# First attention of a two-layer kernel: rotation of k moved from GpSimd to VectorE, k handled ahead of q, a split normalisation and a shorter quantiser

## The chip, the cores and the metric

One core of one Trainium2 chip. The metric is the device time of one execution in microseconds (us). Engines: TensorE (PE in the profile; PEld is its weight load), VectorE (DVE), ScalarE (ACT), GpSimd (POOL), SyncE (SP), whose queue issues the DMAs.

## The reference, cut to what matters

Input x is 8 batches of 512 rows by 128 columns, float32. Two layers, each an attention plus a feed-forward part on the same normalised rows. The change is in the first layer only:

```
x = x + attn0(xn) + ffn0(xn)                       # xn = layernorm(x)
attn0: q, k = rms_norm(q), rms_norm(k)             # 16 heads of 8 columns
       q, k = rotary(q), rotary(k)                 # [x1*c + x2*s, -x1*s + x2*c]
       y = causal(q1, k1, v) - lambda*causal(q2, k2, v);  return y @ Wproj.T
ffn0:  per block of 32: scale = max|x| / 7.5; each value to the nearest point of the
       fp6 grid (step 1/8 below 2, 1/4 below 4, 1/2 above; a tie goes to the lower);
       return dequantised(xn) @ dequantised(W).T + bias
```

The second layer (another attention, and six levels of windowed attention and feed-forward) follows and is untouched.

## The kernel before, in words

The program has stages that run one after the other: the first attention (lines 253 to 792, the span's first 398 us), the attention of the second layer, and the long part after it. One list, `steps` (line 283), gives the order of the first stage: a step is (b, j, k), batch b, group j of four heads (four groups in a batch), k the head in it. Each engine's program walks the same list and issues its share of each step, and semaphores tie them together. Steps with b = -2 and -1 are the prologue, which prepares batches 0 and 1.

In a step TensorE does the scores of one head (L380, L381), the sums over values of the group before (L392), and then one item out of the work around them. That work shares one bank of PSUM, bank 7; `claim` (line 361) makes each new writer of it wait until the last reader has done.

- **Preparation of batch n = b+2** during batch b: transposes of x (step (0,0), L400, copied out by ScalarE, L499), four products with the weights of q, k, v (steps (0,2), (0,3), (1,0), (1,2); L414, copied out by VectorE, L667 and L668), squares by ScalarE (L527) at step (1,3), then `normal(n)` on VectorE at the same step: a sum (L545), a scaling (L547), a root by three Newton rounds (`rsqrt`, L111 to L115: one operation, then three of three) and the product (L550). GpSimd's `rotated(n, 0)` and `rotated(n, 1)` rotate q, then k: two operations of 256 columns (L732, L733) and two of 512 (L734, L735) each. TensorE transposes the rotated q at step (3,0) and k at (3,2) (`FT`, L461), VectorE copies each out (L685), and GpSimd's `parts` splits each into three bfloat16 terms (L743, L746). SyncE writes the terms to DRAM (`written`) and reads each group back as rows for the scores (`packed`, L329), two groups ahead. For batch 1 the transposes are at steps (0,0) and (0,2) of batch 0.
- **The quantiser** of batch b: 17 operations on VectorE (L233 to L249), one at the end of each of the 16 steps, the rest at the last. The weights (128 columns) go through the same 17 operations in the prologue.
- **Outputs of a group** (`outputs`, at k = 1, two groups later): ScalarE copies the sums (L485), TensorE transposes them (L406), VectorE divides (L557, L562; L564 and L565 for the second half of the heads).
- **The end of batch b-1** during batch b: transposes of y (step (1,3), L433) and of the quantised rows (step (2,0), L439), copied by ScalarE (L522, L532), the projections (step (2,3), L449 and L450), and on VectorE the bias (L673) and the residual (L676).

So in the five batches b = 1 to 5 all of this is present; batch 0 has no end of a batch before it, batches 6 and 7 prepare nothing.

The lines that order VectorE at step (1,3) and TensorE's transposes:

```
669                        if in_prep(b) and (j, k) == (1, 3):
670                            normal(n)
457                            m, a = FT[b, j, k]
458                            pe.wait_ge(s_ro, 2 * m + a + 1)
459                            claim(s_fe, 2 * m + a + 1)
```

Of the kernel before, what the change touches and what calls it, by code (L numbers as in the profile page):

```python
# [11 lines left out]
ALU = mybir.AluOpType  # L12
# [72 lines left out]
def program(nc, x, consts, wqkv0, wproj0, wff0, rows0, wqkv1, wo1, wqkv, wo, qkscale, w1, w2, cols, b2, out):  # L85
    with ExitStack() as outer:
# [111 lines left out]
        with ExitStack() as ctx:  # L198
# [26 lines left out]
            def quant_steps(src, dst, nblk):  # L225

                n = nblk * 32
                v, a, bb = qa[:, 0:n], qb[:, 0:n], qc[:, 0:n]
                blk = lambda t: t.rearrange("p (n k) -> p n k", k=32)
                sc, rs = qs[:, 0, 0:nblk], qs[:, 1, 0:nblk]  # L230
                wide = lambda t: t.unsqueeze(2).to_broadcast([P, nblk, 32])
                e = nc.vector
                yield lambda: e.tensor_reduce(sc, blk(src), AX.X, ALU.max, apply_absolute_value=True)  # L233
                yield lambda: e.tensor_scalar(sc, sc, 1.0 / 7.5, 1e-30, ALU.mult, ALU.max)
                yield lambda: e.reciprocal(rs, sc)
                yield lambda: e.tensor_tensor(blk(v), blk(src), wide(rs), ALU.mult)
                yield lambda: e.tensor_tensor(a, v, v, ALU.mult)
                yield lambda: e.tensor_scalar(bb, a, 16.0, 0.25, ALU.is_ge, ALU.mult)
                yield lambda: e.tensor_scalar(a, a, 4.0, 0.125, ALU.is_ge, ALU.mult)
                yield lambda: e.scalar_tensor_tensor(out=a, in0=a, scalar=0.125, in1=bb, op0=ALU.add, op1=ALU.add)  # L240
                yield lambda: e.tensor_scalar(bb.bitcast(I32), a.bitcast(I32), -1.0, float(0x7F000000), ALU.mult, ALU.add)
                yield lambda: e.tensor_tensor(v, v, bb, ALU.mult)
                yield lambda: e.tensor_scalar(v, v, -0.5, None, ALU.add)
                yield lambda: e.tensor_scalar(bb, v, MAGIC, None, ALU.add)
                yield lambda: e.tensor_scalar(bb, bb, -MAGIC, None, ALU.add)
                yield lambda: e.tensor_tensor(v, bb, v, ALU.is_lt)
                yield lambda: e.tensor_tensor(v, v, bb, ALU.add)
                yield lambda: e.tensor_tensor(v, v, a, ALU.mult)
                yield lambda: e.tensor_tensor(blk(dst), blk(v), wide(sc), ALU.mult)  # L249

            NQ = 17

            with ExitStack() as c2:
# [4 lines left out]
                s_sq, s_rd, s_qn, s_ro = sem("squares"), sem("squares_summed"), sem("qk_normal"), sem("qk_rotated")  # L258
                s_ft, s_fe, s_rq, s_rk = sem("qk_transposed"), sem("qkT_sbuf"), sem("q_parts"), sem("k_parts")
# [24 lines left out]
                FT = {(b, 3, 2 * a): (b + 2, a) for b in range(-2, B - 2) if b != -1 for a in range(2)}  # L284
                EARLY = {(-2, 0): 1, (-2, 1): 1, (-1, 0): 2, (-1, 1): 2, (-2, 2): 6}
                SQUARES = [(-2, 1), (-1, 0), (-1, 1)]
                FT.update({(0, 0, a): (1, a) for a in range(2)})
# [11 lines left out]
                def _(sp):  # L299
# [58 lines left out]
                def _(pe):  # L358
# [8 lines left out]
                    for b, j, k in steps:  # L367
# [88 lines left out]
                        if (b, j, k) in FT:  # L456
                            m, a = FT[b, j, k]
                            pe.wait_ge(s_ro, 2 * m + a + 1)
                            claim(s_fe, 2 * m + a + 1)
                            for i in range(NT):  # L460
                                ins = pe.transpose(PS[:, 7, cols_(i)], qks[:, m % 2, i, a * D:(a + 1) * D], ident)  # L461
                            ins.then_inc(s_ft, 1)

                @block.scalar
                def _(act):
# [8 lines left out]
                    for b, j, k in steps:  # L474
# [6 lines left out]
                        if k == 0 and 0 <= t - 2 < GROUPS:  # L481
                            act.wait_ge(s_pv, NT * (t - 1))
                            if t >= 3:
                                act.wait_ge(s_og, t - 2)
                            act.activation(OT[:, :], PS[:, 6, :], ACT.Copy).then_inc(s_oe, 1)  # L485
                        if 0 <= t < GROUPS:
# [41 lines left out]
                        if done(b) and (j, k) == (2, 0):  # L528
                            act.wait_ge(s_dt, b)
                            if b >= 2:  # L530
                                act.wait_ge(s_wo, b - 1)
                            act.activation(xdT[:, :], PS[:, 7, :], ACT.Copy).then_inc(s_de, 1)  # L532

                @block.vector
                def _(dve):
# [7 lines left out]
                    def normal(n):  # L543
# [4 lines left out]
                        rsqrt(link, rms[:, 1, :, :], rms[:, 0, :, :], rms[:, 2, :, :])  # L548
                        q4 = qks[:, n % 2].rearrange("p t (h e) -> p t h e", e=HD)
                        dve.tensor_tensor(q4, q4, rms[:, 1, :, :].unsqueeze(3).to_broadcast([P, NT, 2 * H, HD]), ALU.mult).then_inc(s_qn, 1)  # L550

# [99 lines left out]
                    for b, j, k in steps:  # L651
# [17 lines left out]
                        if in_prep(b) and (j, k) == (1, 3):  # L669
                            normal(n)  # L670
# [9 lines left out]
                        if (b, j, k) in FT:  # L680
                            m, a = FT[b, j, k]
                            dve.wait_ge(s_ft, 2 * m + a + 1)
# [27 lines left out]
                        if 0 <= b < B:  # L710
                            next(work, None)
                            if j == 3 and k == 3:
                                for _ in work:
                                    pass

                @block.gpsimd
                def _(pool):
# [7 lines left out]
                    def rotated(n, a):  # L725
# [10 lines left out]
                        pool.wait_ge(s_ro, 2 * n + a + 1)  # L736

                    def parts(n, a, rest, to, ready, sent):
                        pool.wait_ge(s_fe, 2 * n + a + 1)
# [37 lines left out]
                    for n in range(B):  # L777
# [1184 lines left out]
```

## Time and profile before

| what | value |
|---|---|
| median of 3 runs | 4308.8 us (4302.24 to 4313.85) |
| the profiled execution's own time | 4308.45 us |
| its span, first to last instruction | 4306.6 us |
| busy in the span: PE, DVE, POOL, ACT | 4052.7, 3353.2, 2620.8, 2358.7 us |
| mean granted clock of TensorE | 0.983 of full |
| first scores of the stage (L380) | 63.56 us |
| last operation of the stage on VectorE (L676) | starts at 397.07 us |

The span leaves out 1.85 us of the execution's own time. Times in the timeline count from the span's start. A row of the timeline gives start, duration, engine, line, operation, result<-operands and count; in brackets is the idle time of the engine before it and what ended it. Durations of GpSimd are rough.

### The profile page before, as it was taken

How to read it: one execution, taken by the hardware profiler on the slowest of the kernel's cores; microseconds unless marked ns; L12 is line 12 of the kernel's file. 1: busy time of each engine (PE TensorE's matmuls, PEld its weight loads, DVE VectorE, ACT ScalarE, POOL GpSimd, SP SyncE). 2: the span in 40 equal slices, each digit the busy share in tenths (PEclk: the TensorE clock that was granted, in tenths of full speed). 3: DMA queues.
4: the chain of work that ended last, by engine and by line, in shares of the span. 5: the costliest groups of instructions: out<-in, count | busy, mean ns of one | idle time of the engine just before them, and what ended most of it. 6: DMA issues, size and time to landing. Idle time of an engine off the chain costs nothing. (4 is left out here: it accounts for less than half of the span.)

```text
span 4306.6 us, 164017 instructions
## 1 busy us (share of the span) xinstructions
PE 4052.7 (94%) x68417; PEld 2645.7 (61%) x68417; DVE 3353.2 (78%) x5648; ACT 2358.7 (55%) x3366; POOL 2620.8 (61%) x3609
## 2 busy tenths in 40 slices
PE   4988999989999999999999999999999999999998
PEld 2554333357776577765776666767667676667665
DVE  7786888868787778886888777887778877777786
ACT  3654777745555455554555545555445555455553
POOL 5552111157875477773878737787457875477772
PEclk9998999999999999999999999999999999999999
DMA  2323111123332133321333213333123322133330
GB/s 76 86 80 79 53 53 59 51 63 78 78 83 66 50 78 80 82 65 47 80 83 78 75 32 87 81 77 78 51 64 83 77 78 72 39 76 81 80 77 21
DMA packets 216795, 298.57 MB, mean 69 GB/s; under 512 B 44241, under 2 KB 110801, under 8 KB 215377
## 3 DMA queue, kind: packets, MB, share of 16 engines
q1 hardware_dynamic: 216144, 288.46, 25.4%
q8 instruction: 583, 9.55, 0.9%
q14 instruction: 68, 0.55, 0.0%
HBM read 58.13 MB, written 14.68 MB: 17 GB/s over the span
## 5 line engine op out<-in xcount | busy, mean ns | idle before, releaser
L1657 ACT ACTIVATE ls_r<-PS 128x1024 f32<-128x1024 f32 x192 | 196.7, 1024 | 741.0 <-PE PS L1471 714.7
L1802 DVE TENSOR_TENSOR ls_a<-PS,TC 128x1024 f32<-128x1024 f32 x384 | 467.8, 1220 | 66.2 <-ACT ls_r L1657 63.6
L1812 DVE TENSOR_REDUCE ls_ss<-ls_r 128x16 f32<-128x1024 f32 x384 | 465.9, 1215 | 64.1 <-ACT ls_r L1690 64.1
L1324 POOL TENSOR_TENSOR ls_a<-ls_a,ls_q 128x1024 f32<-128x1024 f32 x192 | 453.8, 2364 | 97.0 <-DVE ls_q L1807 97.0
L1807 DVE TENSOR_TENSOR ls_q<-PS,TS 128x512 f32<-128x512 f32 x768 | 491.6, 682 | 0.0
L1347 POOL TENSOR_TENSOR ls_a<-ls_a,ls_q 128x1024 f32<-128x1024 f32 x192 | 457.0, 2380 | 2.6 <-DVE ls_a L1802 2.6
L1571 PE MATMUL PS<-WO,ls_r 128*128 128x128 f32 x3072 | 400.3, 284 | 0.5 <-ACT ls_r L1700 0.5
L1690 ACT ACTIVATE ls_r<-PS 128x1024 f32<-128x1024 f32 x186 | 190.9, 1026 | 375.6 <-PE PS L1538 375.6
L1344 POOL TENSOR_TENSOR ls_a<-ls_a,ls_rn 128x1024 f32<-128x1024 f32 x192 | 365.3, 1903 | 29.2 <-DVE ls_rn L1881 14.6
L1538 PE MATMUL PS<-WQ,ls_xsT 128*128 128x512 f32 x744 | 380.2, 635 | 0.0
L1571 PEld LDWEIGHTS PS<-WO,ls_r 128*128 128x128 f32 x3072 | 364.6, 195 | 18.2 <-ACT ls_r L1700 1.9
L1349 POOL TENSOR_TENSOR ls_a<-ls_a,ls_rn 128x1024 f32<-128x1024 f32 x192 | 365.6, 1904 | 15.0
L1471 PE MATMUL PS<-WQ,ls_xsT 128*128 128x512 f32 x744 | 367.3, 616 | 2.2 <-DVE XL L1833 1.4
L1481 PE MATMUL PS<-WQ,ls_xsT 128*128 128x512 f32 x744 | 349.6, 592 | 0.0
L1067 DVE TENSOR_REDUCE mxs<-PS 128x2 f32<-128x1024 f32 x256 | 306.0, 1221 | 46.4 <-PE PS L921 44.1
L1002 ACT ACTIVATE PT<-PS 128x512 f32<-128x512 f32 x512 | 282.0, 599 | 108.9 <-PE PS L930 102.7
L1531 PE MATMUL PS<-ls_vb,ls_q 64*32 64x65 f32 x24576 | 286.6, 226 | 34.1 <-issue 28.0
L1455 PE MATMUL PS<-ls_kT,ls_qT 64*32 64x64 f32 x24576 | 318.0, 225 | 0.0
L1819 DVE TENSOR_REDUCE ls_mx<-PS 128x8 f32<-128x512 f32 x384 | 263.4, 686 | 65.2 <-PE PS L1455 60.9
L1455 PEld LDWEIGHTS PS<-ls_kT,ls_qT 64*32 64x32 f32 x24576 | 280.3, 105 | 50.0 <-issue 43.4
L1848 DVE RECIPROCAL ls_rc<-PS 128x14 f32<-128x14 f32 x192 | 47.2, 246 | 335.5 <-PE PS L1531 335.5
L1531 PEld LDWEIGHTS PS<-ls_vb,ls_q 64*32 64x32 f32 x24576 | 259.7, 105 | 72.2 <-issue 71.9
(271 smaller groups left out, 8489.2 us busy)
## 6 DMA issues: line engine op xcount, KB each, us to landing
ls_vb<-ls_vt SPq DMA_DIRECT2D x1152, 130.0 KB
ls_vb<-ls_vt SPq DMA_DIRECT2D x672, 65.0 KB
QT<-scratch SPq DMA_DIRECT2D x576, 32.0 KB
KT<-scratch SPq DMA_DIRECT2D x576, 32.0 KB
scratch<-WQ SPq DMA_DIRECT2D x96, 128.0 KB, 1.9
ls_xs<-XL SPq DMA_DIRECT2D x42, 256.0 KB, 3.2
WQ<-wqkv SPq DMA_DIRECT2D x6, 1536.0 KB, 6.4
ls_vb<-ls_vz SPq DMA_DIRECT2D x96, 65.0 KB
```

Of the source, the lines that this page charges most:

```text
L1324: pool.tensor_tensor(a4[:, 1], a4[:, 1], b4[:, 1], ALU.add).then_inc(s_ck, 1)
L1344: pool.tensor_tensor(a4[:, 1], a4[:, 1], scale(1), ALU.mult).then_inc(s_nk, 1)
L1347: pool.tensor_tensor(a4[:, 0], a4[:, 0], b4[:, 0], ALU.add).then_inc(s_cq, 1)
L1349: pool.tensor_tensor(a4[:, 0], a4[:, 0], scale(0), ALU.mult).then_inc(s_nq, 1)
L1455: ins = pe.matmul(banks(S_BANK[a])[WIN * w:WIN * w + WIN, i * 2 * WIN:(i + 1) * 2 * WIN], qT[r, i, WIN * w:WIN * w + WIN], kT[r, i, k0:k0 ...
L1471: ins = pe.matmul(banks(K_BANK + c), rows, WQ[:, INNER + c * 512:INNER + c * 512 + 512], start=True, stop=True)
L1531: ins = pe.matmul(o[WIN * w:WIN * w + WIN, at:at + DH + 1], PRT[r, i * P + WIN * w:i * P + WIN * w + WIN], VB[q][r, w, i, :], start=True, ...
L1538: ins = pe.matmul(banks(Q_BANK + c), rows, WQ[:, c * 512:c * 512 + 512], start=True, stop=True)
L1571: ins = pe.matmul(banks(W_BANK)[:, 0:D], YT[:, i * P:i * P + P], WO[:, i, :], start=(i == 0), stop=(i == INNER // P - 1))
L1802: nc.vector.tensor_tensor(v4(A[fq])[:, a], src, tab, ALU.mult).then_inc(done, 1)
L1807: ins = nc.vector.tensor_tensor(v4(SW)[:, a, :, lo:lo + h2], src[:, :, hi:hi + h2], TS[:, ft, a, lo:lo + h2].unsqueeze(1).to_broadcast([P, ...
L1812: nc.vector.tensor_reduce(ss[:, fq, a * H:a * H + H], v4(SQ)[:, a], AX.X, ALU.add).then_inc(done, 1)
```

## The change

1. VectorE rotates k itself, in `normal`, straight after L550, with the four operations that GpSimd had for it, and counts it on a new semaphore `s_rr`; GpSimd rotates only q.
2. k is transposed, split, written and (for group 0) packed first, q second.
3. `normal` becomes a generator: for b >= 0 its first part (sum, scaling, first Newton round) stays at step (1,3), and the rest (two rounds, the product, the rotation of k) comes at step (2,1), behind `outputs`. In the prologue both parts run at once.
4. The quantiser has 12 operations in place of 17, and none is issued at the steps of group 2, so it ends with the last step.
5. ScalarE copies the transposed quantised rows (L532) ahead of the exponential of step (2,0), not behind it.

```diff
-                yield lambda: e.tensor_tensor(a, v, v, ALU.mult)
...
-                yield lambda: e.tensor_tensor(v, v, a, ALU.mult)
+                yield lambda: e.tensor_scalar(a.bitcast(I32), v.bitcast(I32), 0x7F800000, None, ALU.bitwise_and)
+                yield lambda: e.tensor_scalar(a, a, 1.0, 0.125, ALU.max, ALU.mult)
+                yield lambda: e.scalar_tensor_tensor(out=bb, in0=a, scalar=MAGIC, in1=v, op0=ALU.mult, op1=ALU.add)
+                yield lambda: e.scalar_tensor_tensor(out=bb, in0=a, scalar=-MAGIC, in1=bb, op0=ALU.mult, op1=ALU.add)
+                yield lambda: e.scalar_tensor_tensor(out=v, in0=a, scalar=MAGIC + 1.0, in1=v, op0=ALU.mult, op1=ALU.add)
+                yield lambda: e.scalar_tensor_tensor(out=v, in0=a, scalar=-MAGIC - 1.0, in1=v, op0=ALU.mult, op1=ALU.add)
+                yield lambda: e.tensor_tensor(v, v, bb, ALU.min)
...
-                        for op, parts, ready, sent in ((0, QP, s_rq, s_wq), (1, KP, s_rk, s_wk)):
+                        for op, parts, ready, sent in ((1, KP, s_rk, s_wk), (0, QP, s_rq, s_wq)):
...
-                    for op in range(2):
+                    for op in (1, 0):
...
-                            m, a = FT[b, j, k]
-                            pe.wait_ge(s_ro, 2 * m + a + 1)
-                            claim(s_fe, 2 * m + a + 1)
+                            m, i = FT[b, j, k]
+                            a = 1 - i
+                            pe.wait_ge((s_ro, s_rr)[a], m + 1)
+                            claim(s_fe, 2 * m + i + 1)
...
                             if n:
-                                act.wait_ge(s_ro, 2 * n)
+                                act.wait_ge(s_ro, n)
+                                act.wait_ge(s_rr, n)
...
+                        for i in range(3):
+                            if i == 1:
+                                yield
+                            link(dve.tensor_tensor(z, y, y, ALU.mult))
+                            link(dve.scalar_tensor_tensor(out=z, in0=z, scalar=-0.5, in1=v, op0=ALU.mult, op1=ALU.mult))
+                            link(dve.scalar_tensor_tensor(out=y, in0=z, scalar=1.5, in1=y, op0=ALU.add, op1=ALU.mult))
...
+                        link(dve.tensor_tensor(a4[:, :, :, 0:half], k4[:, :, :, half:HD], wide(rot[:, 1, :, 0:half], half), ALU.mult))
+                        link(dve.tensor_tensor(a4[:, :, :, half:HD], k4[:, :, :, 0:half], wide(rot[:, 1, :, half:HD], half), ALU.mult))
+                        link(dve.tensor_tensor(k4, k4, wide(rot[:, 0, :, :], HD), ALU.mult))
+                        dve.tensor_tensor(k4, k4, a4, ALU.add).then_inc(s_rr, 1)
+                        yield
...
-                            normal(n)
+                            norm = normal(n)
+                            next(norm)
+                            if b < 0:
+                                next(norm)
+                        if in_prep(b) and b >= 0 and (j, k) == (2, 1):
+                            next(norm)
...
                         if 0 <= b < B:
-                            next(work, None)
+                            if j != 2:
+                                next(work, None)
...
                         rotated(n, 0)
-                        rotated(n, 1)
+                        parts(n, 1, KR, KP, s_rk, s_wk)
                         parts(n, 0, QR, QP, s_rq, s_wq)
-                        parts(n, 1, KR, KP, s_rk, s_wk)
```

## Rows read from the trace of the kernel before

**Rows 1.** The page, part 1: busy time of the engines.

```profile
PE 4052.7 (94%) x68417; PEld 2645.7 (61%) x68417; DVE 3353.2 (78%) x5648; ACT 2358.7 (55%) x3366; POOL 2620.8 (61%) x3609
```

**Rows 2.** The windows view: busy time (x count) of PE, PEld, DVE, ACT, POOL; clock; DMA.

```profile
217.90:221.10 3.20, 1.02 (x13) 1.00 (x10) 3.06 (x5) 1.02 (x2) 2.95 (x3) 1.00 0.30 95
...
221.10:224.50 3.40, 3.40 (x20) 2.83 (x19) 3.30 (x4) 0.06 (x1) 3.13 (x4) 0.51 0.33 96
```

**Rows 3.** The timeline of DVE, b = 2 and 3: start, duration, engine, line.

```profile
171.84 1.22 DVE L545 TENSOR_REDUCE rms<-sq 128x128 f32<-128x1024 f32 x1 [0.94 <-ACT sq L527]
...
211.93 1.22 DVE L545 TENSOR_REDUCE rms<-sq 128x128 f32<-128x1024 f32 x1 [0.94 <-ACT sq L527]
...
215.66 0.29 DVE L113 TENSOR_TENSOR rms<-rms 128x128 f32<-128x128 f32 x1
...
216.65 1.23 DVE L550 TENSOR_TENSOR qk<-qk,rms 128x1024 f32<-128x1024 f32 x1
...
217.79 0.69 DVE L240 SCALAR_TENSOR_TENSOR qb<-qb,qc 128x512 f32<-128x512 f32 x1
...
219.56 0.42 DVE L562 TENSOR_TENSOR Y<-PS,rec 128x256 f32<-128x256 f32 x1
...
223.04 0.69 DVE L673 TENSOR_TENSOR pr<-PS,ROWS 128x512 f32<-128x512 f32 x1
...
226.18 0.69 DVE L685 COPY WQ<-PS 128x512 f32<-128x512 f32 x1
```

**Rows 4.** The timeline of PE, b = 2 and 3.

```profile
188.29 0.63 PE L406 MATMUL PS<-CT,OT 128*128 128x128 f32 x4 [1.33 <-DVE WQ L685]
...
198.30 0.91 PE L414 MATMUL PS<-W,WQ 128*128 128x384 f32 x2 [0.37 <-DVE Y L565]
...
214.07 0.63 PE L406 MATMUL PS<-CT,OT 128*128 128x128 f32 x4 [0.55 <-ACT xdT L532]
...
220.13 0.46 PE L449 MATMUL PS<-WFT,xdT 128*128 128x128 f32 x2 [2.18 <-DVE Y L562]
...
224.20 0.81 PE L461 MATMUL PS<-CT,qk 128*128 128x128 f32 x4
...
227.02 0.63 PE L406 MATMUL PS<-CT,OT 128*128 128x128 f32 x4 [0.23 <-DVE WQ L685]
```

**Rows 5.** The timeline of DVE: operations with GpSimd idle (first two) and busy.

```profile
13.68 0.17 DVE L590 TENSOR_SCALAR sums<-sums 128x4 f32<-128x4 f32 x1
...
13.88 0.69 DVE L591 TENSOR_TENSOR XL<-X,sums 128x512 f32<-128x512 f32 x1
...
62.86 7.11 DVE L608 TENSOR_TENSOR XL<-XL,sums 128x512 f32<-128x512 f32 x6
...
220.02 1.59 DVE L242 TENSOR_TENSOR qa<-qa,qc 128x512 f32<-128x512 f32 x1
```

**Rows 6.** The timeline of POOL: its rotation of 256 and of 512 columns, unblocked.

```profile
35.36 0.62 POOL L732 TENSOR_TENSOR sq<-qk,CT 128x256 f32<-128x256 f32 x1 [22.97 <-DVE qk L550]
...
41.91 1.27 POOL L734 TENSOR_TENSOR qk<-qk,CT 128x512 f32<-128x512 f32 x1
```

**Rows 7.** The timeline of PE: the third group's first scores, the transposes of batch 2.

```profile
97.52 0.61 PE L380 MATMUL PS<-QT,KT 72*128 72x512 bf16 x1 [5.10 <-DMA KT<-scratch]
...
106.92 0.60 PE L461 MATMUL PS<-CT,qk 128*128 128x128 f32 x4
```

**Rows 8.** The timeline of DVE: the start of the stage and batch 0.

```profile
42.41 0.80 DVE L590 TENSOR_SCALAR sums<-sums 128x4 f32<-128x4 f32 x1
...
43.85 0.68 DVE L685 COPY WQ<-PS 128x512 f32<-128x512 f32 x1
...
70.72 1.22 DVE L236 TENSOR_TENSOR qa<-WF,qs 128x128 f32<-128x128 f32 x1
...
77.22 0.69 DVE L685 COPY WQ<-PS 128x512 f32<-128x512 f32 x1
...
103.19 0.42 DVE L562 TENSOR_TENSOR Y<-PS,rec 128x256 f32<-128x256 f32 x1
```

More of the change, by code:

```diff
@@ L236, in quant_steps @@
                 yield lambda: e.tensor_tensor(blk(v), blk(src), wide(rs), ALU.mult)
-                yield lambda: e.tensor_tensor(a, v, v, ALU.mult)
[L238 to L247, printed above, removed]
-                yield lambda: e.tensor_tensor(v, v, a, ALU.mult)
+                yield lambda: e.tensor_scalar(a.bitcast(I32), v.bitcast(I32), 0x7F800000, None, ALU.bitwise_and)
[5 more added lines that the diff above has]
+                yield lambda: e.tensor_tensor(v, v, bb, ALU.min)
                 yield lambda: e.tensor_tensor(blk(dst), blk(v), wide(sc), ALU.mult)
-            NQ = 17
+            NQ = 12
             with ExitStack() as c2:
@@ L283, in program @@
                 steps = (grid(-2, (0, 1)) + grid(-1, (0,)) + [(-2, 3, 0)] + grid(-1, (1,))[0:1] + [(-2, 3, 2)] + grid(-1, (1,))[1:] + grid(-2, (2,)) + [x for b in range(B + 1) for x in grid(b, range(NG))])
-                FT = {(b, 3, 2 * a): (b + 2, a) for b in range(-2, B - 2) if b != -1 for a in range(2)}
+                FT = {(b, 3, 2 * i): (b + 2, i) for b in range(-2, B - 2) if b != -1 for i in range(2)}
                 EARLY = {(-2, 0): 1, (-2, 1): 1, (-1, 0): 2, (-1, 1): 2, (-2, 2): 6}
                 SQUARES = [(-2, 1), (-1, 0), (-1, 1)]
-                FT.update({(0, 0, a): (1, a) for a in range(2)})
+                FT.update({(0, 0, i): (1, i) for i in range(2)})
                 QKV = {(0, 2): 0, (0, 3): 1, (1, 0): 2, (1, 2): 3}
@@ L485, in _ @@
                             act.activation(OT[:, :], PS[:, 6, :], ACT.Copy).then_inc(s_oe, 1)
+                        if done(b) and (j, k) == (2, 0):
+                            act.wait_ge(s_dt, b)
+                            if b >= 2:
+                                act.wait_ge(s_wo, b - 1)
+                            act.activation(xdT[:, :], PS[:, 7, :], ACT.Copy).then_inc(s_de, 1)
                         if 0 <= t < GROUPS:
@@ L525, in _ @@
                             if n:
-                                act.wait_ge(s_ro, 2 * n)
+                                act.wait_ge(s_ro, n)
+                                act.wait_ge(s_rr, n)
                             act.activation(sq[:, :, :], qks[:, n % 2], ACT.Square).then_inc(s_sq, 1)
[L528 to L532, printed above, removed]
                 @block.vector
@@ L547, in normal @@
                         link(dve.tensor_scalar(rms[:, 0, :, :], rms[:, 0, :, :], 1.0 / HD, float(np.finfo(np.float32).eps), ALU.mult, ALU.add))
-                        rsqrt(link, rms[:, 1, :, :], rms[:, 0, :, :], rms[:, 2, :, :])
+                        y, v, z = rms[:, 1, :, :], rms[:, 0, :, :], rms[:, 2, :, :]
+                        link(dve.tensor_scalar(y.bitcast(I32), v.bitcast(I32), -0.5, float(0x5F3759DF), ALU.mult, ALU.add))
+                        for i in range(3):
[4 more added lines that the diff above has]
+                            link(dve.scalar_tensor_tensor(out=y, in0=z, scalar=1.5, in1=y, op0=ALU.add, op1=ALU.mult))
                         q4 = qks[:, n % 2].rearrange("p t (h e) -> p t h e", e=HD)
                         dve.tensor_tensor(q4, q4, rms[:, 1, :, :].unsqueeze(3).to_broadcast([P, NT, 2 * H, HD]), ALU.mult).then_inc(s_qn, 1)
+                        dve.wait_ge(s_qn, n + 1)
+                        k4 = qks[:, n % 2, :, D:2 * D].rearrange("p t (h e) -> p t h e", e=HD)
+                        a4 = sq[:, :, D:2 * D].rearrange("p t (h e) -> p t h e", e=HD)
+                        rot = CT[:, C_ROT:C_XP].rearrange("p (a t e) -> p a t e", a=2, t=NT)
+                        half = HD // 2
+                        wide = lambda z, e: z.unsqueeze(2).to_broadcast([P, NT, H, e])
+                        link(dve.tensor_tensor(a4[:, :, :, 0:half], k4[:, :, :, half:HD], wide(rot[:, 1, :, 0:half], half), ALU.mult))
[3 more added lines that the diff above has]
+                        yield
                     def outputs(s):
@@ L680, in _ @@
                         if (b, j, k) in FT:
-                            m, a = FT[b, j, k]
-                            dve.wait_ge(s_ft, 2 * m + a + 1)
+                            m, i = FT[b, j, k]
+                            a = 1 - i
+                            dve.wait_ge(s_ft, 2 * m + i + 1)
                             if m:
```

5 lines of the change are left out of this document (3 added, 2 removed).

## The prediction, written before the change was run

> **What bounds the kernel now.** I read the page first: TensorE is busy 94% of the span [rows 1], so only time that TensorE waits, or works at a low clock, can be won, and only in the first attention, which is about 398 of 4306.6 us. Everything behind it is untouched and starts when it ends, so a change of the stage should reach the end one for one. Then the timelines of the stage. In the five batches b = 1 to 5 VectorE sets the pace once in each: it begins the normalisation of the next batch when ScalarE's squares arrive, and TensorE's transposes at step (3,1) come 16.45 and 15.09 us after that for b = 2 and 3 (188.29 less 171.84, 227.02 less 211.93) [rows 3, 4]. The other three show 15.10, 16.44 and 16.44, so the mean is 15.9. Inside it TensorE stands 2.18 us before the projections until VectorE has reached the group's outputs, which sit behind the whole normalisation, and 0.23 to 1.33 us before the next transposes [rows 4]. The windows view shows the price beyond the standing: with TensorE busy 1.02 of 3.2 us the granted clock is still 1.00, and in the next 3.4 us it is 0.51, the 1.2 GHz level [rows 2]. Outside this stretch only 0.37 us (L414) and 0.55 us (L406, held by ScalarE's copy) are lost in a batch [rows 4]. In the prologue TensorE waits for the rows of the third group until 97.52; they queue on SyncE behind the terms of batch 1 [rows 7].
>
> **The price of one rotation on VectorE.** No row shows it. Its nearest rows: a two-input operation takes 0.69 us for 512 columns beside an idle GpSimd and 0.42 for 256 [rows 5, 3], so four operations and their links take at least 0.42 + 0.42 + 0.69 + 0.69 + 0.1 = 2.3 us. But GpSimd's rotation of q starts from the same event, L550's end. Beside that rotation six products of 512 columns took 7.11 us, 1.19 each [rows 5]. They follow each other at 0.6 when free, as the 0.69 of a row overlaps the next by about 0.09, so the company cost 0.59 per 512 columns. For 1536 columns that is 1.8, which gives 4.1. One product at step (2,x) took 1.59 [rows 5], and by its 0.9 of excess it would be 2.3 + 2.7 = 5.0. I take **4.0**, near the six, since they ran beside the very same rotation; the ends are 2.3 and 5.0.
>
> The Trainium skill ("SBUF — State Buffer", the section on who interferes with whom) says that a VectorE instruction with two SBUF inputs and a GpSimd one that reads SBUF exclude each other, and that the one which comes second blocks fully. That speaks against putting the two rotations side by side. The slowing in rows 5 agrees in kind; what full alternation would cost is the second rival, from rows.
>
> **Five batches, b = 1 to 5.** VectorE's line from the squares' arrival at 211.93, as the new order has it:
> - first part of the normalisation: sum 1.25, scaling and first guess 0.52 by their like, one round of three operations at 0.33 with their links [rows 3], together 2.75;
> - one quantiser operation, 0.72 by L240 [rows 3]. It no longer sees GpSimd's rotation here, and no other quantiser operation follows until step (3,0);
> - outputs of the group: 0.71, the reciprocal and L562;
> - two Newton rounds 1.96 and L550 at 1.23 [rows 3];
> - rotation of k 4.0;
> - the bias, L673, 0.72.
>
> Sum 12.1: the bias ends at 224.0. The projections it waits for are done earlier now: VectorE frees TensorE's outputs at 216.1, so the 2.18 goes, and TensorE has done L449 and L450 and the scores of step (3,0) by about 220.3. Then it stands again: the transposes of k want both the rotated k and bank 7 free of the bias, at 224.0. Before, they began at 224.20 [rows 4]. **So the wait moves rather than goes**: the rotation stands where the normalisation stood. From there transposes, scores and sums take 2.6 at full clock (224.20 to 227.02 less the 0.23 of waiting) [rows 4], which gives 14.7. The copy of k (0.69) after the residual ends near 225.6, before TensorE asks. Having stood 3.7 us TensorE is likely to meet the 1.2 GHz level in this work: between nothing and 1.7 us lost (a stretch like the one of 3.4 us at 0.51 does half as much [rows 2]), I take 1.0. That makes 15.7 against 15.9, a gain of 0.2. The shorter quantiser lets VectorE reach the next outputs sooner, which saves the 0.37 before L414. ScalarE's move saves the 0.55 before L406, but that lies beside VectorE's line, which decides, and is counted at nothing; if the rotation were free it would count. It puts one exponential 0.6 later, and the scores that need it come two steps on. **Gain 0.6 x 5 = 3.0.**
>
> The five quantiser operations less stand at the last group's steps and at group 2; there GpSimd's rotation used to stretch them (1.59 for 0.69 [rows 5]). All that is off TensorE's path except as counted. GpSimd loses half of its rotations, four operations of 0.62 to 1.27 each when free [rows 6], but starts q's later by the delay of L550. Its conversions start from the copied k near 225.6 not 226.9, and so end sooner than now. If that cover were gone, SyncE's reads, which wait for them, would be late by as much; they have 25 us or more.
>
> **Batch 0.** It has no end of a batch before it, so nothing hides the later rotation. VectorE's outputs end at 103.61 [rows 8], and only then come 1.96 + 1.23 + 4.0 = 7.2: k is ready at 110.8, where TensorE transposed at 106.92 [rows 7]. **Cost 3.9 and about 0.5 of clock, 4.4.** Before, the normalisation ran while TensorE waited for the rows at 97.52; that cover is given up. SyncE's reads of group 6, queued behind the terms of batch 2, have less slack: in the prologue it took 20.3 us from the copy at 77.22 to the scores at 97.52 [rows 7, 8], and here TensorE asks for them some 25 us after the copy (from step (3,1) to (2,1) it takes 25.8, 188.29 to 214.07 [rows 4]). No cost.
>
> **Prologue.** VectorE's line is the tight one to both copies. The rotation of batch 0 adds 4.0 ahead of the copy at 43.85, and takes away what GpSimd's second rotation did to small operations (0.80 where 0.17 is normal [rows 8, 5], on two of them), so +2.8. Batch 1 adds 4.0; the six products lose their company for all but the first, 7.11 to about 4.2, so -2.9; the weights' quantiser has five operations of 0.3 less and is not blocked (1.22 for 0.3 [rows 8], two such), so -3.4. At the copy at 77.22, whose terms gate the rows of 97.52: 2.8 + 4.0 - 2.9 - 3.4 = **+0.5**. The first scores come 2 to 3 us later, which is absorbed, because the next work waits for the same VectorE line. SyncE writes and packs as much as before, k first; each queue carries the same DMAs. The last stretch (batches 6 to 8) has VectorE idle; the quantiser there is worth nothing.
>
> **Sum.** -3.0 + 4.4 + 0.5 = +1.9 on the profiled execution's 4308.45, so 4310.3. That execution is 0.35 below the median of the three runs. A measurement of this kernel can tell about 0.3%, 13 us, from no change, so the forecast is "no difference".
>
> **Rivals.** All hang on the rotation: it counts in five batches, in batch 0 and twice in the prologue, 8 times.
> 1. *The rotations do not disturb each other.* For it: GpSimd and VectorE start on different halves, and L562 beside L732 keeps its 0.42 [rows 3], though it reads PSUM. Against: rows 5. The rotation takes 2.3, 1.7 less, so +1.9 - 13.6 = -11.7; with the shorter wait the clock stays up in about half of the batches, -3: **4294**.
> 2. *Full alternation* (the skill's rule, as a mechanism here): each VectorE operation waits out one of GpSimd's, 0.42 + 0.62 + 0.42 + 0.62 + 0.69 + 1.27 + 0.69 = 4.7 [rows 3, 5, 6]. Then +1.9 + 0.7 x 8 = +7.5: **4316**, slower than before, though not by a measurable amount.
> 3. *The new wait costs the clock everywhere.* At step (3,0) TensorE stands longer at one piece than before (3.7 against 2.18). If the 2.6 of work behind it runs wholly at 1.2 GHz in all six batches, that is 2.2 each lost where 1.0 is counted, with full alternation: +7.5 + 7.2 = +14.7: **4323**. It decides from a rotation of 4.5 on.
>
> **How the numbers follow.** Forecast 0.50, first rival 0.27, second 0.12, third 0.11. Most of the first rival lies beyond -13 once the clock is counted, and little of the forecast does, so faster 0.23, slower 0.09, within 0.3% 0.68. The range goes from 4293, near the first rival, to 4320, between the second and the third.
>
> **What would show it.** In the profile after: L562 at step (2,1) within 5 us of L545, and no wait before L449 (right even if the time is not as forecast). TensorE's wait then stands before L461 at step (3,0), released by the bias or by k's rotation, 3 to 4 us in each of five batches and about 4 in batch 0. The rotation's four operations sum to 4.0; 2.3 is the first rival, 4.7 the second. Behind that wait the granted clock falls to about 0.5 for a stretch. Rows of the third group at about 98.0. The forecast is wrong if no such wait is seen, or if TensorE waits for SyncE's reads anywhere in batches 1 to 3.

## The result, and the profile after

The changed kernel takes 4326.52 us (median of 8 runs, 4318.02 to 4329.59), the kernel before 4311.85 on the same chips (8 runs): a ratio of 1.0032, 95% interval 1.0023 to 1.0042. It is 14.7 us slower, where 1.9 slower was forecast and the range ended at 4320. The profiled execution of each kernel gives the place. The first stage ends where VectorE takes the first maximum of the second attention: at 399.14 us before and at 412.52 after, 13.4 later. What follows takes 3907.5 us of the span before and 3912.2 after, so 4.7 more, which the last experiments are about.

The page of the changed kernel, its span and its engines [rows 1 has the latter before]:

```profile
span 4324.7 us, 163959 instructions
...
PE 4065.2 (94%) x68417; PEld 2651.8 (61%) x68417; DVE 3333.8 (77%) x5635; ACT 2359.0 (55%) x3366; POOL 2582.2 (60%) x3577
```

TensorE is busy 12.5 us longer with the same 68417 instructions: a lower clock, not more work. The timeline of VectorE for b = 2 (start, duration), which answers to [rows 3]:

```profile
183.26 1.22 DVE L543 TENSOR_REDUCE rms<-sq 128x128 f32<-128x1024 f32 x1 [0.67 <-ACT sq L530]
...
187.05 0.42 DVE L578 TENSOR_TENSOR Y<-PS,rec 128x256 f32<-128x256 f32 x1
...
189.46 1.23 DVE L555 TENSOR_TENSOR qk<-qk,rms 128x1024 f32<-128x1024 f32 x1
190.72 0.43 DVE L562 TENSOR_TENSOR sq<-qk,CT 128x256 f32<-128x256 f32 x1
191.19 0.72 DVE L563 TENSOR_TENSOR sq<-qk,CT 128x256 f32<-128x256 f32 x1
191.94 0.99 DVE L564 TENSOR_TENSOR qk<-qk,CT 128x512 f32<-128x512 f32 x1
192.97 1.63 DVE L565 TENSOR_TENSOR qk<-qk,sq 128x512 f32<-128x512 f32 x1
194.53 0.68 DVE L694 TENSOR_TENSOR pr<-PS,ROWS 128x512 f32<-128x512 f32 x1
...
196.47 0.69 DVE L707 COPY WQ<-PS 128x512 f32<-128x512 f32 x1 [0.19 <-PE PS L458]
```

The squares' sum starts at 183.26, the outputs' product (L578) at 187.05, the late product (L555) ends at 190.7, and then stand the four operations of k's rotation: 0.43, 0.72, 0.99, 1.63. Alone they would be 0.42, 0.42, 0.69 and 0.69. They take 3.81 from the first's start to the bias (L694). GpSimd's rotation of q in the same 5 us:

```profile
190.77 0.86 POOL L755 TENSOR_TENSOR sq<-qk,CT 128x256 f32<-128x256 f32 x1 [7.28 <-DVE qk L555]
191.71 0.68 POOL L756 TENSOR_TENSOR sq<-qk,CT 128x256 f32<-128x256 f32 x1
192.47 1.59 POOL L757 TENSOR_TENSOR qk<-qk,CT 128x512 f32<-128x512 f32 x1
194.13 1.59 POOL L758 TENSOR_TENSOR qk<-qk,sq 128x512 f32<-128x512 f32 x1
```

The two engines take turns. VectorE's operations end at 191.15, 191.91, 192.93 and 194.60, GpSimd's at 191.63, 192.39, 194.06 and 195.72, one of each in turn. Each ends about 0.14 less than its free duration after the other engine's last end: 0.28 for 0.42, 0.54 for 0.69, 1.12 for 1.27. Now TensorE (line 376 is L380 of before, 396 L400, 402 L406, 410 L414, 458 L461), which answers to [rows 4, 7]:

```profile
99.30 0.61 PE L376 MATMUL PS<-QT,KT 72*128 72x512 bf16 x1 [5.84 <-DMA KT<-scratch]
...
113.68 1.09 PE L458 MATMUL PS<-CT,qk 128*128 128x128 f32 x4 [3.75 <-DVE WFT L700]
...
195.35 1.09 PE L458 MATMUL PS<-CT,qk 128*128 128x128 f32 x4 [3.85 <-DVE pr L694]
...
199.73 1.12 PE L402 MATMUL PS<-CT,OT 128*128 128x128 f32 x4
...
210.78 0.91 PE L410 MATMUL PS<-W,WQ 128*128 128x384 f32 x2 [0.61 <-DVE Y L581]
```

No wait stands before the projections any more. One of 3.85 us stands before the transposes of step (3,0), released by the bias; it is there in all five batches (19.2 us in sum), and one of 3.75 in batch 0. Behind it the transposes take 1.09 for 0.60, and the next transposes (L402) come 4.38 later. The kernel before needed 2.6 with part of it at the lower clock, and run 4 below shows 2.34 at full clock. The windows view shows why (columns as in [rows 2]):

```profile
185.00:191.40 6.40, 6.40 (x68) 4.39 (x66) 5.89 (x16) 4.28 (x5) 0.63 (x1) 1.00 0.28 83
191.40:195.30 3.90, 0.10 (x2) 0.00 (x0) 3.80 (x5) 1.24 (x1) 3.67 (x4) 0.90 0.31 94
195.30:200.80 5.50, 5.45 (x25) 2.98 (x26) 2.27 (x3) 1.24 (x1) 3.71 (x5) 0.50 0.12 36
```

TensorE is busy 0.10 of 3.9 us, and the 5.5 us behind it run at a granted clock of 0.50, the 1.2 GHz level. The low stretch reaches beyond the transposes of step (3,1), at 199.73: from them to those of (3,2), at 202.66, it takes 2.93, where it took 2.13 before, another 0.80 lost. The account, in us from the two timelines:

| place | before | after | later, beyond the row above |
|---|---|---|---|
| third group's first scores | 97.52 | 99.30 | 1.8 |
| batch 0, transposes of step (3,1) | 109.24 | 118.05 | 7.0 more |
| squares of b = 1 | 132.74 | 141.95 | 0.4 more |
| squares of b = 5 | 291.11 | 306.48 | 6.2 more (1.54 a batch) |
| end of the stage | 399.14 | 412.52 | 2.0 less |

Of the last 2.0, 1.8 is a wait for the rows of a later group, 1.96 at 327.46 before and 0.20 at 341.75 in the changed kernel, which comes there later.

### The profile page after: what moved, and what is told of

It reads as the page before. It is cut to its first block and busy times, and to the rows that moved or that the text cites. A ratio compares the mean times of both kernels' runs of the same rounds, so it can differ in the third digit from the quotient of the medians.

```text
span 4324.7 us, 163959 instructions
## 1 busy us (share of the span) xinstructions
PE 4065.2 (94%) x68417; PEld 2651.8 (61%) x68417; DVE 3333.8 (77%) x5635; ACT 2359.0 (55%) x3366; POOL 2582.2 (60%) x3577
## 5 line engine op out<-in xcount | busy, mean ns | idle before, releaser
L1477 PEld LDWEIGHTS PS<-ls_kT,ls_qT 64*32 64x32 f32 x24576 | 282.0, 105 | 50.3 <-issue 43.7
```

The lines of the kernel that those rows point to most:

```text
L1477: ins = pe.matmul(banks(S_BANK[a])[WIN * w:WIN * w + WIN, i * 2 * WIN:(i + 1) * 2 * WIN], qT[r, i, WIN * w:WIN * w + WIN], kT[r, i, k0:k0 ...
```

## The experiments

Two figures are read from each profile: where the stage ends (399.14 before, 412.52 changed), and the rest of the span behind it. The ratio is always to the kernel before, run beside it; differences to the changed kernel are between medians. No run moves the order of k and q alone. The kernels ran on several chips, as said where it matters. The profile is one execution, and the executions of one kernel differ by up to 20 us, so the end of the stage says more about the stage than the time does.

**1. The quantiser alone.** The kernel before, with the 12-step quantiser and no step of it at group 2.

```diff
-            NQ = 17
+            NQ = 12
...
-                            next(work, None)
+                            if j != 2:
+                                next(work, None)
```

> The kernel before with the 12-step quantiser alone, none of its steps at group 2. My theory (VectorE's line from the squares to the bias paces five batches): one operation of 0.73 us fewer stands ahead of the outputs of step (2,1), and three of 1.4 to 1.6 us fewer between them and the copy of step (3,0), so the wait before the projections falls from 2.2 to 1.5 us, the transposes of step (3,0) come 1.5 to 2 us sooner after the squares, and a batch takes 37.5 to 38 us in place of 39.7: 8 to 11 us faster than the kernel before. Rival (quantiser steps only fill idle time): within 2 us of the kernel before.

4299.94 us, ratio 0.9971 (0.9960 to 0.9981); the stage ends at 388.88, 10.3 sooner than before. A batch takes 36.6 us. VectorE, then TensorE (L444 are the projections, L456 the rotated rows' transposes, L401 the group's), b = 3:

```profile
205.69 1.22 DVE L540 TENSOR_REDUCE rms<-sq 128x128 f32<-128x1024 f32 x1 [0.68 <-ACT sq L522]
...
212.56 0.42 DVE L557 TENSOR_TENSOR Y<-PS,rec 128x256 f32<-128x256 f32 x1
215.26 0.69 DVE L668 TENSOR_TENSOR pr<-PS,ROWS 128x512 f32<-128x512 f32 x1 [2.28 <-PE PS L445]
```

```profile
213.13 0.46 PE L444 MATMUL PS<-WFT,xdT 128*128 128x128 f32 x2 [1.42 <-DVE Y L557]
...
216.16 0.66 PE L456 MATMUL PS<-CT,qk 128*128 128x128 f32 x4 [0.22 <-POOL qk L731]
...
218.53 0.66 PE L401 MATMUL PS<-CT,OT 128*128 128x128 f32 x4
```

The outputs come 6.9 after the squares (7.6 before), the projections wait 1.42 for them and not 2.18, and the bias stands at 215.26, 9.6 behind the squares, where it was 11.1: two stretched operations ahead of it are gone (1.59 and 1.37 in the kernel before, at 220.02 and 221.64), and a third behind it. The transposes shown run at 0.66, the full clock. The rival is refuted, and the gain is larger than expected: 36.6 a batch for 37.5 to 38, and 13.1 in all for 8 to 11. VectorE's line no longer decides: the bias waits 2.28 for the projections, and the transposes wait 0.22 for GpSimd's rotation of q. By the squares of b = 5 this kernel is 12.2 ahead; it gives 2.0 back at the end, where it waits 5.20 for rows at 315.46. Part 4 of the change is the one that pays. How much comes from fewer operations and how much from none at group 2, no run separates.

**2. The normalisation in one piece.** The changed kernel without the split.

```diff
                             next(norm)
-                            if b < 0:
-                                next(norm)
-                        if in_prep(b) and b >= 0 and (j, k) == (2, 1):
-                            next(norm)
+                            next(norm)
```

> The changed kernel with the normalisation in one piece, at step (1,3), k's rotation on VectorE behind it. My theory (the split made the loss of batch 0 and moved the wait of the others): batch 0 has its rotated k in time, so its transposes at (3,0) wait for nothing and some 7 us come back; in b = 1 to 5 the outputs now end some 11 us after the squares' arrival, TensorE waits 5 us before the projections instead of 3.85 before the transposes, and each batch is 0 to 2 us longer: 4321 to 4329 in all. Rival (the loss is the side by side of the two rotations): nothing changes in batch 0 either, as they still run together, and the time stays at 4326 or rises.

4337.64 us, ratio 1.0055 (1.0041 to 1.0069); the stage ends at 419.06. Batch 0 comes right, as expected: its transposes start at 110.37 with no wait. The others are worse than expected, 42.7 to 43.7 us a batch and a wait of 6.95 before the projections (TensorE):

```profile
110.37 0.60 PE L458 MATMUL PS<-CT,qk 128*128 128x128 f32 x4
...
192.17 0.77 PE L445 MATMUL PS<-WFT,xdT 128*128 128x128 f32 x2 [6.95 <-DVE Y L578]
```

The one quantiser operation ahead of the outputs now runs beside GpSimd too and takes 1.75 for 0.69. So the split did help the five batches; with k's rotation on VectorE it was needed.

**3. Only the rotation late.** The product goes back to step (1,3), k's rotation stays at (2,1).

```diff
-                            if i == 1:
-                                yield
...
+                        yield
                         dve.wait_ge(s_qn, n + 1)
```

> The changed kernel with the normalisation up to its product at step (1,3) and only k's rotation at (2,1), behind the outputs. My theory: outputs end 7.4 us after the squares' arrival (10.9 less the rest), the rotation meets only the tail of GpSimd's (2.8 us, not 3.85), the transposes of step (3,0) start about 11 us after the squares (12.1 in the changed kernel), after two short waits (1.5 and 0.5 us) in place of one of 3.85, so TensorE keeps its clock better: 2 to 2.5 us less in each of five batches and 5 to 7 in batch 0, 4308 to 4312 in all. Rival (VectorE simply has too much to do for k's rotation): the wait before the transposes stays over 3 us and the time within 5 us of the changed kernel.

4317.32 us, ratio 1.0005 (0.9995 to 1.0014), 9 us less than the changed kernel and not told from the one before; the stage ends at 398.22, 14.3 sooner than in the changed kernel, 0.9 sooner than before. TensorE for b = 2 and 3 (L445 the projections, L458 the transposes):

```profile
182.67 0.67 PE L445 MATMUL PS<-WFT,xdT 128*128 128x128 f32 x2 [1.96 <-DVE Y L577]
...
187.79 0.63 PE L458 MATMUL PS<-CT,qk 128*128 128x128 f32 x4 [0.68 <-DVE pr L693]
...
221.04 0.46 PE L445 MATMUL PS<-WFT,xdT 128*128 128x128 f32 x2 [1.96 <-DVE Y L577]
...
226.15 0.63 PE L458 MATMUL PS<-CT,qk 128*128 128x128 f32 x4 [2.31 <-DVE pr L693]
```

Two waits, 1.96 and 0.68 or 2.31, stand in place of one of 3.85. Batches take 38.37 and 40.36 in turn, though VectorE's line is the same in both (12.55 from the squares to the transposes). What differs is where the low clock falls:

```profile
182.67:186.00 3.33, 3.33 (x16) 3.33 (x17) 3.26 (x3) 0.00 (x0) 2.93 (x3) 0.52 0.32 97
187.79:192.28 4.49, 4.49 (x40) 2.38 (x41) 3.19 (x6) 2.51 (x3) 2.79 (x4) 1.00 0.12 36
```

```profile
221.04:223.80 2.76, 2.76 (x24) 2.41 (x24) 2.69 (x3) 0.00 (x0) 2.60 (x3) 1.00 0.30 96
226.15:232.21 6.06, 6.06 (x41) 2.94 (x41) 3.19 (x6) 1.92 (x2) 4.29 (x5) 0.72 0.08 23
```

In b = 2 the projections run at 0.52; TensorE only comes later to its wait for VectorE, which is 0.68 and not 2.31, and the work behind it takes 4.49 at full clock. In b = 3 the projections run at full clock, the wait is 2.31, and the same work behind it takes 6.06 at 0.72. A low stretch ahead of the wait costs next to nothing; behind it, it costs 1.6 in these rows and 2.0 a batch.

The rotation was not shortened as I had it: it took 4.4 us (0.68, 1.38, 1.63, 0.69), since each of the first three operations waited out one of GpSimd's. The order of the two waits was right, the price of the rotation wrong. The time, 4317, missed the 4308 to 4312 that I expected.

**4. Work inside the wait.** The changed kernel with the scores of step (3,0) computed four times, to the same place.

```diff
-                            for jt in range(NT):
+                            for jt in list(range(NT)) * (4 if in_prep(b) and b >= 0 and (j, k) == (3, 0) else 1):
```

> The changed kernel with the scores of step (3,0) computed four times over in batches 0 to 5 (the same result is written again; 2.5 us of added TensorE work inside the wait of 3.85). My theory (half of the loss is the clock that falls behind the long wait): the idle stretch is 1.3 us, the granted clock stays at full in the work behind it, transposes to the group's transposes at (3,1) take 2.6 instead of 4.4 us, and the kernel is 7 to 11 us faster than the changed one although it does more. Rival (the clock is not decided by that wait, or the loss is VectorE's line alone): the same time as the changed kernel, or slower by the added work.

4314.80 us, ratio 1.0006 (0.9997 to 1.0015), 11.7 less than the changed kernel with 2.5 us of work more in each of six batches; the stage ends at 396.16, 16.4 sooner (the profile is of an execution of 4305.77, faster than the median). TensorE and the windows around its wait:

```profile
189.92 0.63 PE L458 MATMUL PS<-CT,qk 128*128 128x128 f32 x4 [1.48 <-DVE pr L694]
...
192.26 0.66 PE L402 MATMUL PS<-CT,OT 128*128 128x128 f32 x4
```

```profile
188.40:189.90 1.50, 0.04 (x1) 0.01 (x1) 1.47 (x3) 1.24 (x1) 1.42 (x2) 1.00 0.32 96
189.90:195.40 5.50, 5.48 (x48) 3.19 (x49) 3.76 (x7) 2.48 (x2) 4.00 (x5) 1.00 0.14 42
```

With 1.50 us idle, not 3.9, the clock is 1.00 and the transposes of step (3,1) come 2.34 us after the others, not 4.38. VectorE's line is the same: 12.08 from the squares to the transposes. A batch takes 37.65 for 41.1. Of the 3.5 a batch, 2.8 is work that ran at the lower clock: 2.04 up to the transposes of (3,1) and 0.77 from there to those of (3,2), 2.16 for 2.93. Another 0.6 is the wait before the first product with the weights (L410), which is gone here; why it goes, no run shows. The clock behind the wait is so the cause of the loss in b = 1 to 5: without it the changed order takes 37.65 a batch, less than the 39.6 of the kernel before.

**5. GpSimd rotates k too.** VectorE's four operations go, GpSimd rotates k, then q.

```diff
-                        dve.tensor_tensor(k4, k4, a4, ALU.add).then_inc(s_rr, 1)
...
+                        rotated(n, 1)
                         rotated(n, 0)
```

> The changed kernel with both rotations on GpSimd again, k's first; the split, the order and the rest stay. If the late product (the split) makes the wait, k is rotated by GpSimd alone in about 4.0 us after it, no sooner than VectorE's 3.9 beside GpSimd, so the transposes of step (3,0) still come some 12 us after the squares, behind a wait of 3.4 to 3.9 with the clock at its lower level after it, and the time stays within 5 us of the changed kernel. If VectorE's rotation is to blame (its own work or the side by side), the wait goes and the kernel is 8 us or more faster than the changed one.

4322.41 us, ratio 1.0017 (1.0006 to 1.0029): 4.1 less than the changed kernel. The stage ends at 409.42, 3.1 sooner; TensorE's wait is 3.64, and the third group's scores come at 96.40 for 99.30:

```profile
96.40 0.61 PE L376 MATMUL PS<-QT,KT 72*128 72x512 bf16 x1 [5.89 <-DMA KT<-scratch]
...
191.57 1.12 PE L458 MATMUL PS<-CT,qk 128*128 128x128 f32 x4 [3.64 <-POOL qk L748]
```

So in the batches it matters little who rotates k behind a late product: the wait is 3.64 to 3.88, and a batch takes 39.6 to 41.3 where the changed kernel has 41.0 to 41.3. VectorE's rotation costs the prologue 2.9 us. By the squares of b = 5 this kernel is 5.5 ahead, and it gives 2.4 of that back by the end, where it waits 2.58 for rows at 337.45 (0.20 in the changed kernel).

**6. Batch 0 in one piece**, the others split.

```diff
-                            if b < 0:
+                            if b < 1:
                                 next(norm)
-                        if in_prep(b) and b >= 0 and (j, k) == (2, 1):
+                        if in_prep(b) and b >= 1 and (j, k) == (2, 1):
```

> The changed kernel with batch 0's normalisation and rotation of k in one piece at step (1,3), where TensorE waits for the third group's rows anyway; the other batches stay split. My theory: the transposes of batch 0's step (3,0) come at about 110.3, as in the run with all in one piece, not at 113.7, with no wait ahead of them, and the group's transposes at (3,1) 5 us sooner than 118.05: 5 us off the stage, about 4321 where the changed kernel has 4326. Rival (the later batches catch up whatever batch 0 loses): no difference at the end of the stage.

4351.76 us, ratio 1.0084 (1.0071 to 1.0098): 25 us **slower** than the changed kernel. Yet in the stage both numbers are as expected: transposes at 110.27, the group's at 112.58 for 118.05, and the stage ends 5.5 sooner, at 407.06. The rest of the span takes 3946.1 where it took 3912.2, and its program is the same. The premise that what follows starts when the stage ends and lasts as long as before is false. Runs 9 to 12 follow this up.

**7. The two rotations apart.** GpSimd waits for k's rotation before it rotates q.

```diff
+                        pool.wait_ge(s_rr, n + 1)
                         rotated(n, 0)
```

> The changed kernel with GpSimd's rotation of q begun only when VectorE's of k is done (a wait for the semaphore of k). It prices the side by side: k's four operations take 2.3 us in place of 3.85, the wait before the transposes of (3,0) falls to 2.3, the transposes come 1.5 us sooner in six batches and in the prologue; q's terms are ready later, which nothing waits for. 9 to 12 us off the stage by the rotation alone, and up to 6 more if the clock falls for a shorter time behind the shorter wait. If the side by side costs nothing that counts, the stage ends where the changed kernel's does.

4314.45 us, ratio 1.0003 (0.9994 to 1.0012), 12.1 less than the changed kernel; the stage ends at 395.87, 16.7 sooner. VectorE for b = 3:

```profile
222.27 0.42 DVE L562 TENSOR_TENSOR sq<-qk,CT 128x256 f32<-128x256 f32 x1
222.72 0.43 DVE L563 TENSOR_TENSOR sq<-qk,CT 128x256 f32<-128x256 f32 x1
223.18 0.69 DVE L564 TENSOR_TENSOR qk<-qk,CT 128x512 f32<-128x512 f32 x1
223.91 0.69 DVE L565 TENSOR_TENSOR qk<-qk,sq 128x512 f32<-128x512 f32 x1
224.52 0.68 DVE L694 TENSOR_TENSOR pr<-PS,ROWS 128x512 f32<-128x512 f32 x1
```

The rotation takes 2.25 and not 3.81. The wait is 2.30, a batch 37.96 for 41.1. Of that gain of 3.15, 1.55 is the rotation; 1.25 is the clock, as the work from the transposes of (3,0) to those of (3,2) takes 6.06 for 7.31, still not the 4.50 of run 4; and about 0.4 is a shorter wait before L410. That is as much as run 4 gained, by another way: a shorter wait.

**8. The quantiser and ScalarE's copy**: run 1 with L532 ahead of the exponential.

```diff
+                        if done(b) and (j, k) == (2, 0):
+                            act.wait_ge(s_dt, b)
...
                         if 0 <= t < GROUPS:
```

> The kernel before with the 12-step quantiser (none of its steps at group 2) and ScalarE's copy of the quantised rows ahead of the exponential of step (2,0). Against the quantiser alone: the wait of 0.55 us before the group's transposes at (2,1) goes, but VectorE's line from the squares still sets when the projections start, so the wait before them grows by as much and the time is the same within 1 us of the stage, 0 to 2 us faster at best. Rival: 0.55 us in each of seven batches, about 4 us off the stage.

4304.28 us, ratio 0.9976 (0.9967 to 0.9985), the stage ends at 390.24, 1.4 later than in run 1. In b = 1 and 3 the wait before the projections grew from 1.42 to 1.96, by the 0.55 saved, as expected, and nothing was won. In b = 3 and 4 the transposes behind it were slow (0.79 and 0.84); in b = 1, with the same wait, they were not.

**9 to 12. The same stage, ended a little later.** Two or four operations of 0.7 us are added on VectorE at its end; nobody reads them.

```diff
+                    for _ in range(2):
+                        link(dve.tensor_tensor(qa[:, :], qb[:, :], qc[:, :], ALU.mult))
```

> The kernel with batch 0 in one piece (first stage 5.9 us shorter than the changed kernel's, everything behind it 34 us longer) with two more operations of 0.7 us on VectorE at the stage's end, whose result nobody reads. Theory: the code behind is the same and its levels last 567 or 577 us according to the moment at which they start against something periodic, so a start 1.4 us later changes what follows by far more than 1.4: 10 to 35 us faster than without the two operations. Rival: something in this kernel itself (its program, its layout) makes the levels slow; then it is 1.4 us slower, 4353.

> The same with four such operations, 2.9 us. Theory: again another start, so a third value for what follows, between 3910 and 3950 us, not in proportion to the delay. Rival: 2.9 us slower than the kernel with batch 0 in one piece, 4355.

> The changed kernel with two such operations at the first stage's end. Theory: what follows the stage differs from the changed kernel's 3914 us by up to 10 either way, the stage itself is 1.4 longer. Rival: exactly 1.4 us slower, 4328.

> The kernel before with the 12-step quantiser and two such operations at the first stage's end. It asks how much of that version's gain (13 us, of which the stage's end shows 9.8) is the stage's own. Theory: the stage ends 8.4 us sooner than in the kernel before, and the whole is 3 to 16 us faster, as what follows falls out. Rival: 11.7 us faster than the kernel before, the quantiser's 13.1 less 1.4.

| kernel | operations | time | ratio, interval | stage ends | rest |
|---|---|---|---|---|---|
| batch 0 in one piece | 0 | 4351.76 | 1.0084, 1.0071 to 1.0098 | 407.06 | 3946.1 |
| the same (run 9) | 2 | 4335.69 | 1.0045, 1.0032 to 1.0058 | 405.80 | 3932.6 |
| the same (run 10) | 4 | 4328.54 | 1.0028, 1.0018 to 1.0038 | 407.18 | 3923.8 |
| changed | 0 | 4326.52 | 1.0032, 1.0023 to 1.0042 | 412.52 | 3912.2 |
| the same (run 11) | 2 | 4344.88 | 1.0071, 1.0058 to 1.0084 | 411.76 | 3931.1 |
| quantiser alone | 0 | 4299.94 | 0.9971, 0.9960 to 0.9981 | 388.88 | 3909.3 |
| the same (run 12) | 2 | 4304.49 | 0.9979, 0.9968 to 0.9989 | 390.81 | 3910.9 |

Work of 1.4 us that nobody reads made one kernel 16 us faster and the other 18 slower. In run 12 it cost 4.5, not told from its own 1.4. The rival that such work costs just its own time is refuted. My theory, that the moment at which the rest starts decides, is not shown, and the table speaks against it. Run 10 starts its rest 0.12 us from where the kernel without added work does, and the rest is 22 us shorter. In the profiles of runs 9 and 11 VectorE reached the stage's last own operation (L697) 2.8 and 2.7 us sooner than in the kernels without added work, so their rest starts earlier and not later. The added operations also change VectorE's program, and the chip differs: runs 9 to 12 share one, run 6 ran on another and run 1 on a third. On these three the kernel before took 4313.8, 4314.8 and 4313.1, so the chip alone did not move that kernel. The size in run 11 was beyond the 10 that I had allowed. The windows view of two of the six levels behind the stage, the changed kernel first, then the one with batch 0 in one piece:

```profile
1393.55:1960.84 567.29, 549.18 (x10563) 384.86 (x10561) 441.19 (x743) 298.00 (x418) 390.84 (x551) 0.99 0.27 71
1960.84:2529.35 568.51, 551.00 (x10559) 386.68 (x10558) 441.18 (x743) 297.62 (x417) 390.81 (x551) 0.98 0.27 71
```

```profile
1390.49:1967.24 576.75, 553.40 (x10563) 387.84 (x10561) 442.71 (x743) 297.73 (x418) 390.64 (x551) 0.98 0.27 70
1967.24:2544.07 576.83, 553.59 (x10563) 388.16 (x10561) 442.50 (x743) 297.64 (x418) 390.69 (x551) 0.98 0.27 70
```

The same instructions take 568 us a level in one and 577 in the other, and there four of the six took 576.8 each. TensorE is busy 2.6 to 4.2 us more in each, and waits more. By the clock that each profile lists over its whole span (0.979 and 0.976; 0.984 in the quantiser kernel) low stretches have a part in it. What makes the rest longer or shorter, the starting moment, the program or the chip, no run here separates.

## Why the prediction was wrong, point by point

- **VectorE's line: right.** Twelve point one was forecast from the squares to the end of the bias, and the transposes came 12.09 after them (183.26 to 195.35). The rotation was put at 4.0 between 2.3 and 5.0; it is 3.81 beside GpSimd and 2.25 apart. The two engines did take turns, operation by operation. The 4.7 that I had for that counted every operation at its free duration; by the rows each of the six behind the first takes some 0.14 less, which gives 3.9, as measured (190.72 to 194.60). The Trainium skill's rule (SBUF — State Buffer, Who interferes with whom) names this pair of instructions, and the trace agrees but for the 0.14.
- **The wait moves and does not go: right.** 3.7 was forecast, 3.85 measured, and no wait before L449.
- **The clock behind the wait: the first step that failed.** I counted 1.0 us in a batch and called 1.7 the worst. It was 2.8. The work up to the transposes of (3,1) took 4.38, where 2.34 is its time at full clock (run 4), so 2.04 were lost in it, and another 0.80 up to the transposes of (3,2). My 2.6 "at full clock" was read from a row whose transposes took 0.81 and not 0.60, so they were partly slow already. The mechanism was named, the term mis-sized. In the kernel before, an idle 2.18 had been followed by a low stretch that lay partly on the projections, ahead of VectorE's slower line, so it cost little; run 3 shows both cases side by side. Now it lies on work that everything waits for.
- **The 0.37 saved before L414: not saved.** The wait was 0.37 or 0.74 in turn before, and is 0.61 now. From the transposes of (3,1) to the next squares it took 24.67 on average, where it had taken 23.82; 0.80 of that is the clock, as above. In all a batch is 1.54 longer, not 0.6 shorter: -3.0 was forecast for five, and +6.2 came over four intervals. The fifth can't be told apart, as the wait for rows behind it shrinks by 1.8.
- **Batch 0: +4.4 forecast, +7.0 measured.** The line from VectorE's outputs to the rotated k took 7.1, for 7.2 forecast. The clock is what was missed, twice: the work behind the wait for rows at 99.30 ran low for longer and put the outputs 0.8 later, and behind the wait of 3.75 it cost 2.05. A smaller thing left out is the copy of the quantised weights (L679, here L700), which holds bank 7 and now ends 0.2 behind the rotation. Run 6 takes 5.5 of the 7.0 back.
- **Prologue: +0.5 forecast, +1.8 measured.** The copy forecast 0.5 later comes at 78.62 for 77.22, 1.4 later. Batch 0's part costs 3.2 where 2.8 was booked, and the six products take 4.75 for 7.11, which saves 2.4 and not 2.9. The weights' quantiser is 3.4 shorter, as booked, but part of that belongs to the rotation: with GpSimd rotating k, the quantiser gives 1.1 to 1.2 (runs 1 and 5), and VectorE's rotation then costs 2.9. The last 0.4 lies between the copy and the scores.
- **The quantiser "off TensorE's path except as counted": wrong.** I priced the change's shorter quantiser only by what it did beside the split. Alone it takes 10.3 us off the stage, because it removes what delayed outputs and bias. The other parts together gave back 23.6 (388.88 to 412.52).
- **"One for one": wrong.** What follows lasts 3907 to 3946 us in fourteen profiles. Between the kernels before and after it gives 4.7 of the 18.1 us by which the spans differ, so most of the miss is the stage's.
- **The rivals.** The third (low clock behind all of the work, 4323, chance 0.11) is the one that came, with a rotation of 3.81 where I had it decide from 4.5. It came near the time partly by luck: its alternation was real but cost 3.9 and not 4.7, and its clock term was 2.2 for the 2.8 measured. The first rival, rotations that do not disturb each other, is refuted by the same rows. The reads of SyncE never made a wait in batches 1 to 3, as said.

## What to carry to other kernels

Price an idle stretch of the matrix engine by what lies behind it as well. Here 3.85 us of waiting cost 2.8 us more in the work after it, and filling it with 2.5 us of useless matmuls made a batch 3.5 us shorter. Ask where the low clock falls: ahead of a wait for another engine it cost next to nothing, behind the last wait 2 us a batch (run 3). Try the parts of a bundle one by one: here one part was worth -13 us and the rest +27. And where a result is some 0.3% of a long kernel, add a microsecond of unread work at the changed stage's end, and see whether the time moves by a microsecond, before trusting it.

## What was not expected

- The same 3.9 ms of program took from 3907 to 3946 us, for a reason that stays open: +1.4 us of unread work gave -16 us, +18 us and +5 us in three kernels.
- Two VectorE operations of 256 columns beside GpSimd's took 0.43 and 0.72 when both began together, and 0.68 and 1.38 when GpSimd was already under way (run 3). Each waits out the GpSimd operation that it meets, so the length of that one counts: the 1.38 stood beside one of 512 columns.
